# ScalarE in SyncE's place as the issuer of the next pair's graph loads

## The chip, the cores and the metric

One core of one Trainium2 chip (trn2). The metric is the device time of one execution in microseconds. Beside it stands a profiled execution, whose span runs from its first to its last instruction.

## The reference

Sixteen graphs `x` of 512 nodes and 256 features share one adjacency matrix. A gated graph network makes three steps, with the same matrix for both directions, and a residual and a layer norm follow:

```python
for _ in range(3):
    a_in  = jnp.einsum('nm,bmd->bnd', in_mat, h)
    a_out = jnp.einsum('nm,bmd->bnd', out_mat, h)
    av = jnp.concatenate([a_in, a_out], axis=-1)
    z  = sigmoid(_lin(av, w3_w, w3_b) + _lin(h, u3_w, u3_b))
    r  = sigmoid(_lin(av, w4_w, w4_b) + _lin(h, u3_w, u3_b))
    hv = tanh(_lin(av, w5_w, w5_b) + _lin(r * h, u5_w, u5_b))
    h  = (1.0 - z) * h + z * hv
return _layernorm(x + h, axis=-1)
```

## The kernel before

Everything runs on one core, in float32 products split into a head and a rest (three matmuls for one product: head x head, head x rest, rest x head). TensorE makes the products, ScalarE the sigmoids, the tanh and the casts that give the heads, VectorE the rests, sums, gating and statistics.

**Units.** One step of one graph is a unit, and two graphs (a pair, with parity 0 and 1) are worked on in turn: units 0, 2, 4 of a pair are the three steps of graph 0, units 1, 3, 5 those of graph 1. There are 8 pairs (PAIRS) of 6 units (UNITS), so 48 units; u counts all of them. The first and the last pair are written out, the six between are passes 1 to 6 of a loop, on each engine. The two units at the start use a plain aggregation (plain_aggregation), the others one with seven products of half-size blocks (block_aggregation).

**A unit on TensorE.** The aggregation, then twelve products of the state with u3 into ps_r (state_products, L476), then the update gate's products (w3, L490), the reset gate's (w4 less w3, added onto the same ps_r, L501, which waits for z_ready), the candidate's products with w5, and those with u5, which wait for rh_head and rh_rest.

**A unit on ScalarE** (L716): candidate (the tanh of the unit before), copies and casts of the aggregation (snap, chain_head, square_head; state_head, L671, casts the new state and waits for h_ready), then gate(u, 0) and gate(u, 1) (the sigmoids of the update gate, L708), then the sigmoids of the reset gate (L763). After the first of these, nodes_landed waits for the next unit's node rows, and first_nodes_head (L693) casts them. Then come rh_head (L774) and the casts of the sums of nodes.

**A unit on VectorE** (L1133): the new state h of the unit before, its transposition within blocks (transpose_blocks), the rests of the aggregation, the rest of the state; then, when hn has landed (hn_moved), first_sums_of_nodes (L879, L881), reset_state for both halves (L1044: r times h, waits for r_ready) with second_sum_of_nodes between them, reset_rest (rh_rest), and the rests of the nodes for the next unit. In unit 1 and unit 3 of a pair the statistics of a finished graph stand in it too, in unit 1 also the residual of one.

**SyncE issues every DMA.** In each unit send (L289) stores the two halves of the transposed state to DRAM (bounce, 256 KB each, L293) and brings them back in eight DMAs of 64 KB (L301) into hn, or into hn_ended in units 0 and 5. In unit 1 and unit 2 load_next (L281) follows it: the load of the next pair's graph of parity 0 or 1 into its own rows of x_all (512 KB, L265), and the load of the same graph in transposed form into xt (512 KB, L270), where that parity's part is free once h_ready shows that its first new state exists. In units 3 and 5 the results of the pair before are stored (L277). The rows in x_all are first read in unit 5 (parity 0) and in unit 0 of the next pair (parity 1).

SyncE works strictly in the order written, and so does every other engine; between engines there are only the semaphores.

Of the kernel before, what the change touches and what calls it, by code (L numbers as in the profile page):

```python
# [50 lines left out]
def gated_graph_resnorm(nc, B, N, D, x, x_t, adj_t, u3_t, w4_t, w3_t, w5_t, u5_t, biases, out):  # L51
    C = N // P
    K = D // P
    PAIRS = B // 2
    UNITS = 2 * STEPS
# [18 lines left out]
    with ExitStack() as ctx:  # L74
# [18 lines left out]
        x_all = sb("x_all", [P, B, C * D])  # L93
        xt = sb("xt", [P, 2, K, N])
# [51 lines left out]
        x_landed = [sem("x_even_landed"), sem("x_odd_landed")]  # L146
# [115 lines left out]
        @block.sync  # L262
        def _(sp):
            def load_x(pair, parity):
                sp.dma_start(x_all[:, bass.ds(2 * pair + parity, 1), :],  # L265
                             x[bass.ds(2 * pair + parity, 1), :, :].rearrange("b p f -> p b f"),
                             ).then_inc(x_landed[parity], 16)

            def load_xt(pair, parity):
                sp.dma_start(xt[:, parity, :, :],  # L270
                             xt_dram[bass.ds(2 * pair + parity, 1), :, :, :].rearrange("b p k n -> p (b k) n"),
                             ).then_inc(xt_landed[parity], 16)

            def store(pair, parity):

                sp.wait_ge(out_ready, 2 * pair + parity + 1)
                sp.dma_start(out[bass.ds(2 * pair + parity, 1), :, :].rearrange("b p f -> p b f"),  # L277
                             x_all[:, bass.ds(2 * pair + parity, 1), :],
                             ).then_inc(out_stored, 16)

            def load_next(pair, parity):  # L281

                sp.wait_ge(x_landed[parity], 16 * (pair + 1))
                load_x(pair + 1, parity)

                sp.wait_ge(h_ready, 2 * (UNITS * pair + parity + 1))
                load_xt(pair + 1, parity)

            def send(u, landing, residuals):  # L289

                for k in range(K):
                    sp.wait_ge(blocks_ready, K * (u - 1) + k + 1)
                    sp.dma_start(bounce[k], v[:, k, :]).then_inc(blocks_stored[k], 16)  # L293

                for k in range(K):
                    sp.wait_ge(blocks_stored[k], 16 * u)
                    if k == 0 and residuals is not None:

                        sp.wait_ge(y_ready, residuals)
                    for j in range(Q):  # L300
                        sp.dma_start(landing[E * j:E * (j + 1), :, k * HF:(k + 1) * HF], bounce_blocks[k][j]  # L301
                                     ).then_inc(hn_sent, 16)

            def unit(i, k_unit, first_pair=False, last_pair=False):
                if k_unit == 0:
                    if not first_pair:
                        send(UNITS * i + k_unit, hn_ended, 2 * i - 1)
                elif k_unit == UNITS - 1:
                    send(UNITS * i + k_unit, hn_ended, None if first_pair else 2 * i)
                else:  # L310
                    send(UNITS * i + k_unit, hn, None)
                if k_unit in (1, 2) and not last_pair:
                    load_next(i, k_unit - 1)
                if k_unit in (3, 5) and not first_pair:
                    store(i - 1, k_unit // 4)


            for c in range(C):
                sp.dma_start(adj_raw[:, c, :], adj_dram[:, c, :]).then_inc(adj_landed[c], 16)
                if c == 0:  # L320
                    load_x(0, 0)
            load_xt(0, 0)
            for w in names:
                sp.dma_start(w_raw[w].rearrange("p a k d -> p (a k d)"), w_dram[w]
                             ).then_inc(w_landed[w], 16)
                if w == "u3":
                    sp.dma_start(bias_raw[:, :, :].rearrange("p b k -> p (b k)"), biases
                                 ).then_inc(bias_landed, 16)
            load_x(0, 1)
            load_xt(0, 1)  # L330

            for k_unit in range(UNITS):
                unit(0, k_unit, first_pair=True)
            with sp.Fori(1, PAIRS - 1) as i:
                for k_unit in range(UNITS):
                    unit(i, k_unit)
            for k_unit in range(UNITS):
                unit(PAIRS - 1, k_unit, last_pair=True)

            store(PAIRS - 1, 0)  # L340
            for half in range(HALVES):
                part = slice(half * CH * D, (half + 1) * CH * D)

                if half:
                    sp.wait_ge(last_half_ready, CH)
                else:
                    sp.wait_ge(out_ready, B)
                sp.dma_start(out[B - 1, :, part], x_all[:, B - 1, part]).then_inc(out_stored, 16)

            sp.wait_ge(out_stored, 16 * (B - 1 + HALVES))  # L350
# [275 lines left out]
        def _(act):  # L626
# [32 lines left out]
            def square_head(u, k, half, summed):  # L659

                act.wait_ge(square_summed, squares_before(u) + summed)
                nc.scalar.copy(square(a_head, k, half), square(r, k, half)).then_inc(a_head_ready, 1)
# [22 lines left out]
            def nodes_landed(u, pair, parity, ended):  # L685

                if ended:
                    act.wait_ge(x_landed[parity], 16 * (pair + 1))
                else:
                    act.wait_ge(hn_sent, 16 * K * Q * u)  # L690
# [14 lines left out]
            def gate(u, o):  # L705
# [2 lines left out]
                nc.scalar.activation(z[:, o, :], ps_r[:, o, :], ACT.Sigmoid, bias=bias[:, 0, o:o + 1]  # L708
                                     ).then_inc(z_ready, 1)

            def last_scaled(c):

                return nc.scalar.activation(x_all[:, B - 1, c * D:(c + 1) * D], ps_turned[c], ACT.Identity,
                                            bias=offset[:, 1, c:c + 1], scale=rstd[:, 1, c:c + 1])

            def unit(i, k_unit, last_pair=False):  # L716
# [24 lines left out]
                else:  # L741
# [11 lines left out]
                    square_head(u, 0, 0, 2)  # L753
                    square_head(u, 1, 1, 1)
                    square_head(u, 1, 0, 3)
                for o in range(K):
                    gate(u, o)
                if very_first:
                    weight_head("w5")
                for o in range(K):  # L760

                    act.wait_ge(r_done, 2 * u + o + 1)
                    nc.scalar.activation(r[:, o, :], ps_r[:, o, :], ACT.Sigmoid, bias=bias[:, 1, o:o + 1]  # L763
                                         ).then_inc(r_ready, 1)
                    if o == 0 and very_first:
                        weight_head("u5")
                    if o == 0 and not very_first and not final:
                        whole = rows(pair, other) if ended else moved_rows
                        nodes_landed(u, pair, other, ended)
                        first_nodes_head(whole)  # L770
                for k in range(K):

# [522 lines left out]
```

## Time and profile before

| | |
|---|---|
| median of 3 runs | 916.78 us (916.54 to 917.17) |
| profiled execution | 916.19 us |
| its span | 914.0 us |
| TensorE busy | 905.6 us (99%) |
| VectorE busy | 777.4 us (85%) |
| ScalarE busy | 542.2 us (59%) |
| GpSimd busy | 28.5 us (3%) |
| mean DMA traffic | 85 GB/s, all but 28 of its packets on one queue |

Times in the rows are microseconds from the start of the span. In a timeline the bracket behind an instruction says how long its engine was idle before it and who ended that. Issuing instructions, which the profile lists under SPq for SyncE, are not counted as busy. A DMA share of 1 means that all 16 DMA engines were busy. PEclk is the granted TensorE clock as a share of full speed.

### The profile page before, as it was taken

What the parts mean: (1) busy time and instruction counts of PE and PEld (TensorE: products, weight loads), DVE (VectorE), ACT (ScalarE), POOL (GpSimd) and SP (SyncE); (2) the same over time, 40 slices, a digit from 0 to 9 for tenths busy, and PEclk for the clock granted to TensorE, in tenths of its full rate; (3) what the DMA queues carried; (4) which work ended last, traced back from release to release, by engine and by line L of the source; (5) the groups of instructions that cost most, each with busy time, mean ns of one, the idle gap of its engine ahead of it and who ended that gap; (6) DMA issues with size and microseconds to landing.
All of it is one profiled execution on the core that took longest, in us unless ns stands there. A gap on an engine that the chain in (4) does not pass through costs nothing.

```text
span 914.0 us, 15401 instructions
## 1 busy us (share of the span) xinstructions
PE 905.6 (99%) x4917; PEld 788.8 (86%) x4917; DVE 777.4 (85%) x1592; ACT 542.2 (59%) x1042; POOL 28.5 (3%) x42
## 2 busy tenths in 40 slices
PE   9999999999999999999999999999999999999997
PEld 7888888888888888888888888888888888888886
DVE  7988789887898888988889788888888888888886
ACT  5655566656665566656665666656655666556654
POOL 0000000000000000000000000000000000000001
PEclk9999999999999999999999999999999999999999
DMA  6322212332123211331113311233122421221212
GB/s 230 93 93 77 63 47 93 107 99 72 46 92 124 82 69 47 114 118 66 69 48 126 125 46 69 71 117 111 46 78 75 138 76 46 92 70 47 70 58 104
DMA packets 78252, 77.98 MB, mean 85 GB/s; under 512 B 8593, under 2 KB 56721, under 8 KB 78225
## 3 DMA queue, kind: packets, MB, share of 16 engines
q1 hardware_dynamic: 78224, 77.63, 25.7%
q8 instruction: 15, 0.25, 0.1%
q14 instruction: 13, 0.10, 0.0%
HBM read 44.57 MB, written 33.03 MB: 85 GB/s over the span
## 4 chain that ended last, share of the span: by engine, by line
PE 97%; DMA 1%; ACT 0%; DVE 0%; SPq 0%; POOL 0%; issue 0%; ACTq 0%; DVEq 0%; POOLq 0%
PE ps_r L481 14%; PE ps_r L400 10%; PE ps_r L399 10%; PE ps_r L401 10%; PE ps_v L399 9%; PE ps_v L400 9%; PE ps_v L401 9%; PE ps_agg L439 7%; PE ps_agg L446 7%; PE ps_agg L441 7%; PE ps_x L446 1%; PE ps_x L441 1%; PE ps_x L439 1%; DMA xt<-in_x_t 1%; PE ps_agg L405 1%; ACT x_all L814 0%
## 5 line engine op out<-in xcount | busy, mean ns | idle before, releaser
L708 ACT ACTIVATE z<-ps_r,bias 128x512 f32<-128x512 f32 x96 | 66.3, 690 | 148.5 <-PE ps_r L401 148.5
L399 PE MATMUL ps_r<-a_head,w_head 128*128 128x512 f32 x384 | 149.4, 389 | 0.0
L400 PE MATMUL ps_r<-a_rest,w_head 128*128 128x512 f32 x384 | 149.4, 389 | 0.0
L401 PE MATMUL ps_r<-a_head,w_rest 128*128 128x512 f32 x384 | 149.4, 389 | 0.0
L439 PE MATMUL ps_agg<-adj_head,hn_head 128*128 128x256 f32 x552 | 144.6, 285 | 0.0
L441 PE MATMUL ps_agg<-adj_rest,hn_head 128*128 128x256 f32 x552 | 143.0, 281 | 0.0
L446 PE MATMUL ps_agg<-adj_head,hn_rest 128*128 128x256 f32 x552 | 110.9, 283 | 0.0
L441 PEld LDWEIGHTS ps_agg<-adj_rest,hn_head 128*128 128x128 f32 x552 | 104.8, 190 | 1.8
L439 PEld LDWEIGHTS ps_agg<-adj_head,hn_head 128*128 128x128 f32 x552 | 104.0, 188 | 1.8
L657 ACT COPY rh<-ps_agg 128x256 f32<-128x256 f32 x184 | 68.8, 374 | 52.2 <-PE ps_agg L446 49.6
L763 ACT ACTIVATE r<-ps_r,bias 128x512 f32<-128x512 f32 x96 | 66.3, 690 | 39.9 <-PE ps_r L401 39.9
L446 PEld LDWEIGHTS ps_agg<-adj_head,hn_rest 128*128 128x128 f32 x552 | 85.4, 191 | 0.0
L399 PEld LDWEIGHTS ps_r<-a_head,w_head 128*128 128x128 f32 x384 | 72.1, 188 | 15.2 <-issue 0.2
L1044 DVE TENSOR_TENSOR rh<-r,ht 128x512 f32<-128x512 f32 x64 | 44.3, 692 | 48.2 <-ACT r L763 47.6
L401 PEld LDWEIGHTS ps_r<-a_head,w_rest 128*128 128x128 f32 x384 | 72.1, 188 | 15.0
L400 PEld LDWEIGHTS ps_r<-a_rest,w_head 128*128 128x128 f32 x384 | 72.1, 188 | 14.8
L645 ACT ACTIVATE v<-ps_v,bias 128x512 f32<-128x512 f32 x94 | 65.0, 691 | 32.3 <-PE ps_v L401 31.7
L481 PE MATMUL ps_r<-ht_head,u_head 128*128 128x512 f32 x192 | 75.3, 392 | 0.2 <-DVE u_rest L830 0.2
L481 PE MATMUL ps_r<-ht_rest,u_head 128*128 128x512 f32 x192 | 75.2, 392 | 0.0
L481 PE MATMUL ps_r<-ht_head,u_rest 128*128 128x512 f32 x192 | 74.7, 389 | 0.0
L399 PE MATMUL ps_v<-rh_head,u_head 128*128 128x512 f32 (+1 forms) x192 | 74.4, 388 | 0.0
L401 PE MATMUL ps_v<-rh_head,u_rest 128*128 128x512 f32 (+1 forms) x192 | 74.3, 387 | 0.0
(135 smaller groups left out, 1931.0 us busy)
## 6 DMA issues: line engine op xcount, KB each, us to landing
bounce<-v SPq DMA_DIRECT2D x94, 256.0 KB, 2.0
hn<-bounce SPq DMA_DIRECT2D x256, 64.0 KB, 2.0
x_all<-in_x SPq DMA_DIRECT2D x16, 512.0 KB, 3.7
xt<-in_x_t SPq DMA_DIRECT2D x16, 512.0 KB, 4.5
hn_ended<-bounce SPq DMA_DIRECT2D x120, 64.0 KB, 2.0
out<-x_all SPq DMA_DIRECT2D x15, 512.0 KB, 2.7
x_all<-in_w_t SPq DMA_DIRECT2D x3, 512.0 KB, 8.3
x_all<-in_adj_t SPq DMA_DIRECT2D x4, 256.0 KB, 5.4
```

What stands on the lines that cost most here:

```text
L399: nc.tensor.matmul(acc, lhs_head, rhs_head, start=first, stop=False, skip_group_check=joins)
L400: nc.tensor.matmul(acc, lhs_head, rhs_rest, start=False, stop=False, skip_group_check=joins)
L401: return nc.tensor.matmul(acc, lhs_rest, rhs_head, start=False, stop=last, skip_group_check=joins)
L439: nc.tensor.matmul(acc, hn_head[:, h, c, :], adj_head[:, a, c, :], start=c == 0 and not joins, stop=False, skip_group_check=joins)
L441: nc.tensor.matmul(acc, hn_head[:, h, c, :], adj_rest[:, a, c, :], start=False, stop=False, skip_group_check=joins)
L446: last = nc.tensor.matmul(acc, hn_rest[:, h, c, :], adj_head[:, a, c, :], start=False, stop=c == CH - 1, skip_group_check=joins)
L481: nc.tensor.matmul(ps_r[:, o, :], weights[:, k, o * P:(o + 1) * P], state[:, parity, k, :], start=n % 6 == 0, stop=n % 6 == 5)
L645: nc.scalar.activation(v[:, o, :], ps_v[:, o, :], ACT.Tanh, bias=bias[:, 2, o:o + 1]).then_inc(v_ready, 1)
L657: nc.scalar.copy(snaps[n], acc).then_inc(snap_ready, 1)
L708: nc.scalar.activation(z[:, o, :], ps_r[:, o, :], ACT.Sigmoid, bias=bias[:, 0, o:o + 1]).then_inc(z_ready, 1)
L763: nc.scalar.activation(r[:, o, :], ps_r[:, o, :], ACT.Sigmoid, bias=bias[:, 1, o:o + 1]).then_inc(r_ready, 1)
L1044: nc.vector.tensor_tensor(rh[:, k, :], r[:, k, :], h[:, k, :], ALU.mult).then_inc(rh_ready, 1)
```

## The change

ScalarE issues the loads of the next pair's graphs, in units 1 and 2 of each pair but the last, between its casts of the aggregation and the two sigmoids of the update gate. SyncE loses them; the state's moves (bounce, hn) and the results stay with it. In units 0 and 5 ScalarE's wait for the landed rows of x_all moves from behind the first sigmoid of the reset gate to ahead of it. The loads at the very start stay on SyncE.

```diff
--- before.py
+++ after.py
@@ -278,14 +278,6 @@
                              x_all[:, bass.ds(2 * pair + parity, 1), :],
                              ).then_inc(out_stored, 16)
 
-            def load_next(pair, parity):
-
-                sp.wait_ge(x_landed[parity], 16 * (pair + 1))
-                load_x(pair + 1, parity)
-
-                sp.wait_ge(h_ready, 2 * (UNITS * pair + parity + 1))
-                load_xt(pair + 1, parity)
-
             def send(u, landing, residuals):
 
                 for k in range(K):
@@ -301,7 +293,7 @@
                         sp.dma_start(landing[E * j:E * (j + 1), :, k * HF:(k + 1) * HF], bounce_blocks[k][j]
                                      ).then_inc(hn_sent, 16)
 
-            def unit(i, k_unit, first_pair=False, last_pair=False):
+            def unit(i, k_unit, first_pair=False):
                 if k_unit == 0:
                     if not first_pair:
                         send(UNITS * i + k_unit, hn_ended, 2 * i - 1)
@@ -309,8 +301,6 @@
                     send(UNITS * i + k_unit, hn_ended, None if first_pair else 2 * i)
                 else:
                     send(UNITS * i + k_unit, hn, None)
-                if k_unit in (1, 2) and not last_pair:
-                    load_next(i, k_unit - 1)
                 if k_unit in (3, 5) and not first_pair:
                     store(i - 1, k_unit // 4)
 
@@ -335,7 +325,7 @@
                 for k_unit in range(UNITS):
                     unit(i, k_unit)
             for k_unit in range(UNITS):
-                unit(PAIRS - 1, k_unit, last_pair=True)
+                unit(PAIRS - 1, k_unit)
 
             store(PAIRS - 1, 0)
             for half in range(HALVES):
@@ -707,6 +697,18 @@
                 act.wait_ge(z_done, 2 * u + o + 1)
                 nc.scalar.activation(z[:, o, :], ps_r[:, o, :], ACT.Sigmoid, bias=bias[:, 0, o:o + 1]
                                      ).then_inc(z_ready, 1)
+
+            def load_next(pair, parity):
+
+                act.wait_ge(x_landed[parity], 16 * (pair + 1))
+                act.dma_start(x_all[:, bass.ds(2 * (pair + 1) + parity, 1), :],
+                              x[bass.ds(2 * (pair + 1) + parity, 1), :, :].rearrange("b p f -> p b f"),
+                              ).then_inc(x_landed[parity], 16)
+
+                act.wait_ge(h_ready, 2 * (UNITS * pair + parity + 1))
+                act.dma_start(xt[:, parity, :, :],
+                              xt_dram[bass.ds(2 * (pair + 1) + parity, 1), :, :, :].rearrange("b p k n -> p (b k) n"),
+                              ).then_inc(xt_landed[parity], 16)
 
             def last_scaled(c):
 
@@ -753,12 +755,16 @@
                     square_head(u, 0, 0, 2)
                     square_head(u, 1, 1, 1)
                     square_head(u, 1, 0, 3)
+                if k_unit in (1, 2) and not last_pair:
+                    load_next(i, k_unit - 1)
                 for o in range(K):
                     gate(u, o)
                 if very_first:
                     weight_head("w5")
                 for o in range(K):
 
+                    if o == 0 and ended and not very_first and not final:
+                        nodes_landed(u, pair, other, ended)
                     act.wait_ge(r_done, 2 * u + o + 1)
                     nc.scalar.activation(r[:, o, :], ps_r[:, o, :], ACT.Sigmoid, bias=bias[:, 1, o:o + 1]
                                          ).then_inc(r_ready, 1)
@@ -766,7 +772,8 @@
                         weight_head("u5")
                     if o == 0 and not very_first and not final:
                         whole = rows(pair, other) if ended else moved_rows
-                        nodes_landed(u, pair, other, ended)
+                        if not ended:
+                            nodes_landed(u, pair, other, ended)
                         first_nodes_head(whole)
                 for k in range(K):
 
```

## Rows read from the trace of the kernel before

**Rows 1.** Section 1 of the page: busy time, share and instructions of each engine.
```profile
PE 905.6 (99%) x4917; PEld 788.8 (86%) x4917; DVE 777.4 (85%) x1592; ACT 542.2 (59%) x1042; POOL 28.5 (3%) x42
```

**Rows 2.** Busy time by stretch: length, each engine, PEclk, DMA share, GB/s.
```profile
125.00:237.00 112.00, 112.00 (x615) 97.86 (x614) 96.07 (x200) 67.08 (x130) 3.41 (x4) 1.00 0.26 85
```

**Rows 3.** Instructions of line 301: duration ns min/median/max, first and last start.
```profile
L301 SPq DMA_DIRECT2D hn<-bounce x256: 303/432/1678, 33.1 to 876.2; - x128
```

**Rows 4.** SyncE in order of time: start us, us, queue, line, operation, count.
```profile
37.40 0.43 SPq L265 DMA_DIRECT2D x_all<-in_x  x1
37.88 0.43 SPq L270 DMA_DIRECT2D xt<-in_x_t  x1
...
145.16 4.48 SPq L301 DMA_DIRECT2D hn<-bounce  x8
...
257.09 3.67 SPq L301 DMA_DIRECT2D hn<-bounce  x8
261.08 0.38 SPq L265 DMA_DIRECT2D x_all<-in_x  x1
261.65 0.40 SPq L270 DMA_DIRECT2D xt<-in_x_t  x1
```

**Rows 5.** ScalarE in order of time, unit at 255 us.
```profile
257.02 1.02 ACT L662 CAST a_head<-r 128x256 fp32r<-128x256 f32 x3 [0.16 <-DVE r L840]
260.59 0.69 ACT L708 ACTIVATE z<-ps_r,bias 128x512 f32<-128x512 f32 x1 [2.55 <-PE ps_r L401]
```

**Rows 6.** ScalarE and TensorE's weight loads in order of time, second unit.
```profile
35.30 1.05 ACT L682 CAST adj_head<-x_all 128x1024 fp32r<-128x1024 f32 x1 [2.03 <-DVE x_all L929]
36.73 0.69 ACT L708 ACTIVATE z<-ps_r,bias 128x512 f32<-128x512 f32 x1 [0.38 <-PE ps_r L401]
...
37.67 0.19 PEld L399 LDWEIGHTS ps_r<-a_head,w_head 128*128 128x128 f32 x1
```

**Rows 7.** VectorE in order of time, unit at 255 us.
```profile
262.34 0.42 DVE L879 TENSOR_TENSOR hn_sums<-hn 128x256 f32<-128x256 f32 x1
...
265.39 0.69 DVE L1044 TENSOR_TENSOR rh<-r,xt 128x512 f32<-128x512 f32 x1
```

**Rows 8.** All engines in order of time, unit at 143 us.
```profile
151.58 0.42 DVE L879 TENSOR_TENSOR hn_sums<-hn 128x256 f32<-128x256 f32 x1 [1.21 <-DMA hn<-bounce]
...
153.46 0.69 DVE L1044 TENSOR_TENSOR rh<-r,xt 128x512 f32<-128x512 f32 x1
...
154.07 1.47 DVE L830 TENSOR_TENSOR rh_rest<-rh,rh_head 128x512 fp32r<-128x512 f32 x2
...
155.70 0.19 PEld L399 LDWEIGHTS ps_v<-rh_head,u_head 128*128 128x128 f32 x1
```

**Rows 9.** Busy time by stretch, last two columns DMA share and GB/s.
```profile
259.20:262.20 3.00, 3.00 (x14) 2.46 (x14) 3.00 (x7) 0.94 (x2) 0.00 (x0) 1.00 0.53 136
262.20:265.20 3.00, 3.00 (x15) 2.49 (x14) 2.04 (x9) 2.17 (x4) 0.11 (x1) 1.00 0.90 337
147.30:151.30 4.00, 4.00 (x19) 3.33 (x18) 3.08 (x7) 1.38 (x2) 0.00 (x0) 1.00 0.57 139
...
54.60:58.10 3.50, 3.50 (x17) 2.91 (x16) 0.11 (x1) 1.38 (x2) 0.00 (x0) 1.00 0.61 143
166.00:170.20 4.20, 4.20 (x20) 3.50 (x19) 1.89 (x5) 1.55 (x3) 0.00 (x0) 1.00 0.46 102
37.50:38.90 1.40, 1.40 (x8) 1.17 (x7) 1.24 (x2) 0.69 (x1) 0.00 (x0) 1.00 0.74 139
```

**Rows 10.** VectorE in order of time, units at 31, 50 and 164 us.
```profile
38.93 0.42 DVE L879 TENSOR_TENSOR hn_sums<-hn 128x256 f32<-128x256 f32 x1 [0.19 <-DMA hn<-bounce]
...
41.54 0.69 DVE L1044 TENSOR_TENSOR rh<-r,xt 128x512 f32<-128x512 f32 x1 [0.33 <-ACT r L763]
...
60.18 0.69 DVE L1044 TENSOR_TENSOR rh<-r,ht 128x512 f32<-128x512 f32 x1 [0.28 <-ACT r L763]
...
172.11 0.69 DVE L1044 TENSOR_TENSOR rh<-r,ht 128x512 f32<-128x512 f32 x1 [0.21 <-ACT r L763]
```

## The prediction

> **What bounds the kernel now.** I read the busy shares first. TensorE is busy for 905.6 of the 914.0 us [rows 1], so the question is at once whether anything is left for the other engines to give or to take. The table by stretches answers it: in the window of 112 us of one pass of the loop (six units of 18.65 us) TensorE is busy for 112.00 us, at a granted clock of 1.00 of full speed, which is the 2.4 GHz level [rows 2]; the later passes read the same. TensorE has no idle time between the first unit and the last. The only idle time is in the start (before 13.2 us, not touched) and in the tail (after 905.8 us, not touched: the last pair loads nothing). So an edit to ScalarE's or SyncE's order can't take time away from the middle of the kernel. It can only add, by making TensorE wait. Everything below therefore asks: which of TensorE's inputs come closer to the moment at which it needs them?
>
> The profiled execution took 916.19 us with a span of 914.0; the median of the three runs is 916.78, 0.59 above it. I work out differences against the profiled execution and put their sum on the median.
>
> **Part 1: SyncE loses 28 issues.** One pair's loads are two for graph 0 (in the unit with index 1) and two for graph 1 (index 2), for seven pairs: 28 issues. On SyncE they take 0.38 and 0.40 us [rows 4] and stand behind the eight small DMAs that bring the state back (hn<-bounce): those run from 257.09 to 260.76, the loads go out at 261.08 and 261.65. SyncE's next work is the bounce of the following unit, a unit of 18.65 us after this one's. Nothing waits for SyncE there, so taking the loads off it gives nothing. Worth: 0.
>
> **Part 2: ScalarE gains 28 issues and 28 waits.** The waits hold nothing up: the x_landed count was reached some 70 us before, and the h_ready count is exactly the one that the cast of the second half of the state (L671) has just waited for in the same unit. The issues cost sequencer time on ScalarE. No row shows an issue on ScalarE. The nearest are SyncE's: 0.38, then 0.19 for the address and the wait, then 0.40 [rows 4]; with as much address work ahead of the first, some 1.16 us per unit. The place is good: ScalarE's casts of the aggregation end at 257.02 + 1.02 = 258.04, and the first sigmoid of the update gate starts at 260.59 after 2.55 us of idleness, for it waits for TensorE [rows 5]. 1.16 us goes into 2.55 with 1.4 to spare; an issue could cost twice what it does on SyncE and still be hidden. Without that cover the sigmoid would come later by what sticks out, and TensorE's reset gate, which waits for z, soon after it. Thirteen of the 14 units are of this kind: 0.
>
> The fourteenth is the second unit of the first pair, which runs the plain aggregation. There ScalarE casts adjacency sums until 35.30 + 1.05 = 36.35 and the sigmoid follows at 36.73, only 0.38 later [rows 6]. With constant addresses the two issues take 0.43 + 0.05 + 0.43 = 0.91, from 37.40 to 38.31 [rows 4]. The sigmoid then starts at 37.26 and ends at 37.95 instead of 37.42. TensorE's weight load for the reset gate stands at 37.67 and its matmul at 37.89 [rows 6]. So it waits 0.3 us, once. Bounds: 0, if ScalarE's sequencer issues while the cast before still runs, and 1.6, if the issue is one of the long ones: SyncE has single issues of up to 1.678 us among 256 [rows 3], and this would be ScalarE's first. I take 0.3, because the median issue is 0.4 and the long ones are rare.
>
> **Part 3: the loads move forward in time, into the state's way.** This is the part that can hurt. The loads used to stand behind the eight small DMAs in one queue. Now they go out at about 258.2 in the steady units, while the small ones are still being issued (to 260.76). All of them use the same DMA engines. First the margin. VectorE takes up the landed state at 262.34 in the unit of index 1, and its product for the second half of the reset state starts at 265.39 [rows 7]. In the same unit of the pass before, the state landed later, and VectorE ran without a gap from 151.58 to 153.46, 1.88 us, and just kept up [rows 8]. So in the steady unit the sums could start at 265.39 - 1.88 = 263.51, 1.17 us later than they do. After that there is almost nothing left: the last of rh_rest ends at 154.07 + 1.47 = 155.54 and TensorE's weight load for it stands at 155.70 [rows 8], 0.16 us. Margin: 1.17 + 0.16 = 1.33 us. The unit of index 2 is alike.
>
> Next, how late the state can come. From 259.2, when the first bytes of a load issued at 258.2 could move, the small DMAs still need 0.53 x 3.0 = 1.6 us of the engines (the share in the stretch to 262.2), and a pair of loads needs 0.90 x 3.0 = 2.7 us (the stretch after) [rows 9]. Even if every byte of the loads went first, all would be through at 259.2 + 4.3 = 263.5, 1.3 us later than 262.2 now. That is just inside the margin of 1.33. If the engines share their time evenly, the small DMAs, which ask for only half of it, are hardly late at all. So in the ten steady units (passes 2 to 6): 0, with a margin that may be down to nothing.
>
> In the first two pairs SyncE issues the state more slowly (4.48 us for eight at 145 us, against 3.67 [rows 4]), and the margin is smaller. The unit at 145 us: worst case 147.3 + 0.57 x 4.0 + 2.7 = 152.3 against 151.3, 1.0 late, with a margin of 0.16: up to 0.8 us of stall. The unit at 164: 166.0 + 0.46 x 4.2 + 2.7 = 170.6 against 170.2, margin 0.21 + 0.16: up to 0.1. The unit at 50: 54.6 + 0.61 x 3.5 + 2.7 = 59.4 against 58.1, margin 0.28 + 0.16: up to 0.9. The unit at 31: 37.5 + 0.74 x 1.4 + 2.7 = 41.2 against 38.9, margin 1.0 (41.54 less 1.62 of the same VectorE work, less 38.93) + 0.16: up to 1.2 [rows 9, 10]. Together 0 to 3.0 us. I take 0.3, near the lower end, since the small DMAs come at an even pace that leaves the engines about half free and can catch up.
>
> The Trainium skill ("DMA: Bandwidth & Descriptors", Queues, rings and completion order) has each DMA engine go round between the queues it has work for, packet by packet, which would lie between my two bounds; the second queue is not in any trace here. The same page (Issuing engines are not separate DMA queues) says that issuing from several engines saves only the sequencer's issue time, which by part 1 is worth nothing here.
>
> **Part 4: the wait for x_landed, ahead of the first reset sigmoid in units 0 and 5 of a pair.** It is passed long before in either place. 0.
>
> **Sum.** 0.3 + 0.3 = 0.6 us: 916.78 + 0.6 = 917.4.
>
> **The rivals.** (a) The state comes too late in every loading unit: slower. Mechanism: SyncE's remaining small issues are held up while ScalarE issues (0.38 + 0.40, some 0.8 us) and the loads go first at the engines (1.3 us). It decides from 1.33 us of lateness. At full strength each of the ten steady units loses 1.3 + 0.8 - 1.33 = 0.77 us, 7.7 together, and the four early ones their 3.0 and up to 0.8 each: 13.9, that is 930.7; at half strength some 7, 924. For it speaks that the margin after VectorE's chain is only 0.16 us and that the worst sum comes within 0.03 us of the limit. Against it: the engines are half free while the small DMAs run [rows 9], so both extremes have to come together. The Trainium skill ("Perfetto Trace Analysis", DMA Instruction, HWDGE) has one descriptor generator shared by the two issuing sequencers under a lock, with the wait counted into the issue. By that rule SyncE's issues would be stretched as in this rival, a result that no row here shows or excludes.
> (b) Issuing costs more on ScalarE than on SyncE: one long first issue at 36.4 us gives +1.6, 918.4; only an issue pair over 2.7 us would cost in each unit, which is more than three times SyncE's.
> (c) The change shows no effect at all: the loads are hidden in both places, the first unit's issues run under the cast. 916.8.
> (d) Faster: TensorE would have to run its products closer than now. They are spaced alike in every unit, whether loads move beside them or not, so only scatter remains.
>
> **How the numbers follow.** Forecast (0.6 us, from 0 to 1.8 and at its bounds to 3.3) 0.62; (c) 0.10; (b) 0.07; (a) 0.17; (d) 0.04. About 0.2% (1.8 us) is what a measurement of this kernel tells from no change: faster by more 0.04; within it the forecast, (c) and most of (b), 0.77; slower (a) with 0.17 and the upper bounds of the forecast with 0.02, 0.19. The range of 8 in 10 runs from 916.3 (the runs before are 0.6 apart) to 920.5, the sum of the early units' worst cases and the first unit's 0.3 (3.3) with some of (a).
>
> **What would show each step.** Right: ScalarE's idle time before the first sigmoid still ends by TensorE; two DMA queues, the new one with some 14 MB and 28 issues of about 0.4 us; the small DMAs in the steady units still 3.67 us for eight; VectorE's sums start between 262.3 and 263.5 in their unit; TensorE busy 112.00 of 112.00. Wrong: small DMAs of more than 0.46 us each, VectorE's wait for hn above 41.5 us in total by more than 14, a new wait of TensorE for rh_rest or z, or a pass of the loop longer than 111.9 us.

## The result, and the profile after

The changed kernel takes 937.09 us (median of 5, 936.26 to 938.89) against 916.79 (916.54 to 917.22): ratio 1.0223, 95% interval 1.0212 to 1.0234. The forecast was 917.4 in a range to 920.5. It is 20.3 us slower, far outside the range, where next to nothing was forecast.

The page of the changed kernel: span, busy times, DMA queues.

```profile
span 936.1 us, 15391 instructions
...
PE 912.5 (97%) x4917; PEld 788.1 (84%) x4917; DVE 774.7 (83%) x1592; ACT 543.7 (58%) x1042; POOL 27.5 (3%) x42
...
q1 hardware_dynamic: 72400, 62.95, 21.0%
q10 hardware_dynamic: 5824, 14.68, 4.8%
```

TensorE's 99% [rows 1] have become 97%. The loads stand on a second queue, 14.68 MB in 28 issues, as the change says. The changed kernel's waits name the chain (engine, line, whom it waited for: us in total, times, longest). VectorE's wait for the landed state was 41.5 us before and is 78.3 now; the first product with the reset state had no idle time ahead of it before and now has 15.3 us:

```profile
DVE hn_sums L886 <- DMA hn<-bounce: 78.3, 31, 6.0
...
PEld ps_v L389 <- ACT rh_head L781: 20.8, 14, 2.3
...
ACT hn_head L683 <- DMA hn<-bounce: 17.9, 14, 2.2
...
PE ps_v L389 <- ACT rh_head L781: 15.3, 14, 1.9
```

Fourteen times TensorE waits for rh_head, and there are fourteen units with loads. One of them in full, pass 2, unit 1, the same unit as in [rows 4, 5, 7]. It begins 9.20 us later than there (the bounce at 264.25 instead of 255.05). ScalarE with its issues (ACTq), in order of time:

```profile
266.72 0.37 ACTq L704 DMA_DIRECT2D x_all<-in_x  x1
266.83 0.40 ACT L652 CAST a_head<-r 128x256 fp32r<-128x256 f32 x1
267.19 0.42 ACTq L709 DMA_DIRECT2D xt<-in_x_t  x1
269.78 0.69 ACT L698 ACTIVATE z<-ps_r,bias 128x512 f32<-128x512 f32 x1 [2.54 <-PE ps_r L391]
...
272.50 0.69 ACT L769 ACTIVATE r<-ps_r,bias 128x512 f32<-128x512 f32 x1 [0.67 <-PE ps_r L391]
273.88 0.62 ACT L683 CAST hn_head<-hn 128x512 fp32r<-128x512 f32 x1 [0.69 <-DMA hn<-bounce]
274.40 0.69 ACT L769 ACTIVATE r<-ps_r,bias 128x512 f32<-128x512 f32 x1
```

SyncE in the same unit:

```profile
264.25 1.66 SPq L285 DMA_DIRECT2D bounce<-v  x2
266.29 3.68 SPq L293 DMA_DIRECT2D hn<-bounce  x8
```

VectorE, and TensorE's weight load for the first product with the reset state:

```profile
273.88 0.43 DVE L886 TENSOR_TENSOR hn_sums<-hn 128x256 f32<-128x256 f32 x1 [2.38 <-DMA hn<-bounce]
...
275.76 0.68 DVE L1051 TENSOR_TENSOR rh<-r,xt 128x512 f32<-128x512 f32 x1
```

```profile
277.16 0.19 PEld L389 LDWEIGHTS ps_v<-rh_head,u_head 128*128 128x128 f32 x1 [1.04 <-ACT rh_head L781]
```

The DMA engines in that unit (last two columns: busy share, GB/s), then the bytes of each queue from 268.2 to 271.5 (packets, MB, share of the 16 engines; q10 is ScalarE's, q1 SyncE's):

```profile
268.20:271.50 3.30, 3.30 (x16) 2.73 (x15) 3.30 (x7) 1.05 (x2) 0.00 (x0) 1.00 1.00 348
271.70:272.95 1.25, 1.25 (x7) 1.05 (x6) 0.00 (x0) 0.58 (x2) 0.00 (x0) 1.00 1.05 183
273.10:273.90 0.80, 0.80 (x6) 0.64 (x5) 0.02 (x1) 0.11 (x2) 0.00 (x0) 1.00 0.00 0
```

```profile
q10 hardware_dynamic: 394, 0.98, 82.6%
q1 hardware_dynamic: 362, 0.17, 17.6%
```

Read from the top: the two issues take 0.37 and 0.42 us and are over at 267.61, long before the sigmoid at 269.78; its idle time is 2.54 us as before. SyncE issues its eight pieces in 3.68 us as before. Nothing is late yet. But from 268.2 to 271.5 the engines move 348 GB/s, 1.15 MB in all: 0.98 MB of the pair of loads and only 0.17 MB of the pieces, 52 GB/s where the pieces alone had moved at some 137. Then the engines work off the rest of the pieces, at 183 GB/s until 272.95; the last packet is through at 273.10, and the state is seen as landed at 273.88. That is 264.68 on the clock of the kernel before, where it had landed by 262.34 [rows 7]: 2.34 us late. ScalarE waits for it between its two reset sigmoids (0.69 us, and the second sigmoid moves from +1.36 to +1.90 us behind the first), VectorE waits 2.38 us with both halves of r times h queued behind, and TensorE's weight load for the reset state, due at 276.16, comes at 277.16.

In sum over the program: ScalarE's first cast of x_all rows (unit 5 of the first pair) is at 118.10 instead of 114.64 us, the one that opens pass 2 at 254.48 instead of 245.23, the one that opens the last pair at 827.10 instead of 804.89. So the four loading units of the first pair and pass 1 lose 9.25 us, the ten of passes 2 to 6 lose 12.96, 1.3 each; together 22.2, against 22.1 between the two spans. The unit shown is one of the mildest. Set against the first update sigmoid of their unit, VectorE's sums start 2.3 to 3.6 us later than before in the ten steady units, and TensorE's weight load 1.0 to 2.0 us.

In the four early units the same weight loads come 1.4, 2.1, 1.9 and 2.2 us late, 7.6 together. Some 1.5 of the remaining 1.7 us have another cause. In pass 1, unit 2, TensorE stood idle for 1.89 us until 181.30, and right after it the granted clock fell to 0.50, the 1.2 GHz level, for 3.4 us (column behind the engines: PEclk):

```profile
181.50:184.90 3.40, 3.40 (x9) 2.62 (x9) 2.68 (x6) 1.84 (x4) 0.00 (x0) 0.50 0.00 0
```

The kernel before has no such stretch between its first unit and its tail. Of the five timed executions the two with a mean granted clock of 0.996 and 0.997 took 938.34 (the profiled one) and 938.89 us, the three at 0.998 took 936.26 to 937.09. So the stalls alone cost some 20 us, and in some executions the clock adds to them.

### The profile page after: what moved, and what is told of

It is laid out like the page before. It is cut to its first block, busy times and chain, and to the rows that moved or that the text cites. A ratio compares the mean times of both kernels' runs of the same rounds, so it can differ in the third digit from the quotient of the medians.

```text
span 936.1 us, 15391 instructions
## 1 busy us (share of the span) xinstructions
PE 912.5 (97%) x4917; PEld 788.1 (84%) x4917; DVE 774.7 (83%) x1592; ACT 543.7 (58%) x1042; POOL 27.5 (3%) x42
## 3 DMA queue, kind: packets, MB, share of 16 engines
q10 hardware_dynamic: 5824, 14.68, 4.8%
## 4 chain that ended last, share of the span: by engine, by line
PE 67%; DVE 11%; DMA 10%; SPq 5%; issue 5%; ACT 2%; DVEq 0%; POOL 0%; ACTq 0%; POOLq 0%
PE ps_r L471 10%; DMA hn<-bounce 7%; PE ps_r L391 7%; PE ps_r L390 7%; PE ps_r L389 7%; PE ps_v L389 6%; PE ps_v L390 6%; PE ps_v L391 6%; PE ps_agg L429 5%; PE ps_agg L436 5%; PE ps_agg L431 5%; SPq L293 5%; DMA bounce<-v 3%; DVE hn_rest L837 2%; DVE v L976 2%
## 5 line engine op out<-in xcount | busy, mean ns | idle before, releaser
L389 PE MATMUL ps_v<-rh_head,u_head 128*128 128x512 f32 (+1 forms) x192 | 77.2, 402 | 15.3 <-ACT rh_head L781 15.3
L886 DVE TENSOR_TENSOR hn_sums<-hn 128x256 f32<-128x256 f32 x32 | 13.6, 425 | 78.3 <-DMA hn<-bounce 78.3
```

Source lines behind the costliest of these rows:

```text
L389: nc.tensor.matmul(acc, lhs_head, rhs_head, start=first, stop=False, skip_group_check=joins)
```

## The experiments

The theory (A) after this reading: the loads get to the DMA engines ahead of the state's pieces, these pile up, and everything that stands in order behind the wait for hn is late. The rivals: (B) issuing on ScalarE, or a second queue, costs by itself; (C) the moved wait in units 0 and 5. Each run is timed against the kernel before on the same chip.

**The loads behind the landed state.** ScalarE still issues all 28, but after the cast of the node rows.

```diff
-                if k_unit in (1, 2) and not last_pair:
-                    load_next(i, k_unit - 1)
                 for o in range(K):
                     gate(u, o)
...
                         first_nodes_head(whole)
+                        if k_unit in (1, 2) and not last_pair:
+                            load_next(i, k_unit - 1)
```

> The changed kernel, but ScalarE issues the two loads behind the cast of the landed node rows (between the two sigmoids of the reset gate), so that the state's eight pieces have landed before a byte of a load moves. Theory A (the loads overtake the state's pieces at the DMA engines): the time goes back to 916.5 to 917.6 us, TensorE has no wait for rh_head. Rival B (issuing on ScalarE costs by itself, whatever else is in flight): some 1.2 us of issues now stand right ahead of the second reset sigmoid, so it would stay at 930 us or above. Rival C (the moved wait in units 0 and 5): stays at 937.

Measured: 916.63 against 916.62 us, ratio 0.9999 (0.9990 to 1.0009). ScalarE in pass 2, unit 1:

```profile
264.06 0.35 ACTq L704 DMA_DIRECT2D x_all<-in_x  x1
264.37 0.61 ACT L683 CAST hn_head<-hn 128x512 fp32r<-128x512 f32 x1
264.51 0.40 ACTq L709 DMA_DIRECT2D xt<-in_x_t  x1
265.14 0.69 ACT L767 ACTIVATE r<-ps_r,bias 128x512 f32<-128x512 f32 x1 [0.16 <-PE ps_r L391]
```

The issues (0.35 and 0.40 us) run beside the sigmoid and the cast, and the second reset sigmoid keeps its 1.36 us behind the first. The whole loss is gone with the same issues on the same engine and queue. B and C fall for this place.

**The moved wait alone**, in the kernel before.

```diff
+                    if o == 0 and ended and not very_first and not final:
+                        nodes_landed(u, pair, other, ended)
                     act.wait_ge(r_done, 2 * u + o + 1)
...
-                        nodes_landed(u, pair, other, ended)
+                        if not ended:
+                            nodes_landed(u, pair, other, ended)
```

> The kernel before with one thing of the change: the wait for the landed rows of x_all in units 0 and 5 stands ahead of the first reset sigmoid. A and B: 916.8 within 0.6. C: up to 937.

916.75 us against 916.62, ratio 1.0000 (0.9989 to 1.0010). C is out.

**The issues without the bytes.** The kernel before, and ScalarE issues two small DMAs at the place of the change.

```diff
+            def small_loads(pair, parity):
+                for n in range(2):
+                    act.dma_start(scrap[:, bass.ds(4 * pair + 2 * parity + n, 1), :],
+                                  biases[:, 0:2].rearrange("p (b f) -> p b f", b=1)).then_inc(scrap_landed, 16)
...
+                if k_unit in (1, 2) and not last_pair:
+                    small_loads(i, k_unit - 1)
                 for o in range(K):
                     gate(u, o)
...
```

> The kernel before, loads on SyncE as they were, and beside them ScalarE issues two DMAs of 8 bytes in each of 128 partitions at the place where the change puts its loads: the same number of issues and descriptors at the same moment on the second queue, without the bytes. A: 916.8 to 917.8, no wait of TensorE. B (issue time, a descriptor generator held by the other sequencer, a second queue as such): most of the 20 us, 930 to 937; then SyncE's eight issues take over 4 us in the steady units.

916.57 us, ratio 0.9999 (0.9989 to 1.0010). ScalarE, then SyncE's eight pieces, in pass 2, unit 1:

```profile
257.73 0.38 ACTq L715 DMA_DIRECT2D scrap<-in_biases  x1
258.24 0.38 ACTq L715 DMA_DIRECT2D scrap<-in_biases  x1
```

```profile
257.38 3.66 SPq L303 DMA_DIRECT2D hn<-bounce  x8
```

Two issues of 0.38 us at the changed kernel's place, SyncE's pieces 3.66 us: a second queue and its issues cost nothing. It takes the bytes. (Packets on the second queue were fewer here, 4,032 against the changed kernel's 5,824, so the number of descriptors was near the real one and not the same.)

**One queue, loads in front.** The kernel before, SyncE issues the loads between the bounce and the eight pieces.

```diff
                     sp.dma_start(bounce[k], v[:, k, :]).then_inc(blocks_stored[k], 16)
+                if between is not None:
+                    between()
...
-                    send(UNITS * i + k_unit, hn, None)
-                if k_unit in (1, 2) and not last_pair:
-                    load_next(i, k_unit - 1)
+                    loads = k_unit in (1, 2) and not last_pair
+                    send(UNITS * i + k_unit, hn, None, (lambda: load_next(i, k_unit - 1)) if loads else None)
```

> The kernel before, with SyncE itself issuing the two loads behind the two bounce DMAs and ahead of the eight pieces that bring the state back: one queue, loads in front. A, if it is the moment that counts and not the second queue: slower than the change, since all of the pieces stand behind 1 MB (2.7 us of engines) and the issues take 1.0 us of SyncE: lateness 2.7 to 3.7 less 1.33 of margin, 14 units, 936 to 950. A, if what hurts is the sharing between two queues: about 1.0 us late only (the issues run while SyncE would wait for the bounce to be stored), 917 to 920. B and C: 916.8.

935.24 us against 916.62, ratio 1.0202 (1.0182 to 1.0223), a little below the 936 to 950 of the first reading and far from the other two. SyncE, then ScalarE's cast of the node rows, in pass 2, unit 1:

```profile
262.45 1.66 SPq L293 DMA_DIRECT2D bounce<-v  x2
264.43 0.36 SPq L265 DMA_DIRECT2D x_all<-in_x  x1
264.97 0.39 SPq L270 DMA_DIRECT2D xt<-in_x_t  x1
265.49 3.71 SPq L304 DMA_DIRECT2D hn<-bounce  x8
```

```profile
272.05 0.62 ACT L695 CAST hn_head<-hn 128x512 fp32r<-128x512 f32 x1 [0.66 <-DMA hn<-bounce]
```

The bounce is 7.40 us later than in the kernel before, so the state lands at 272.05 - 7.40 = 264.65, within 0.03 us of the changed kernel's 264.68. The loss needs neither ScalarE nor a second queue; both kernels have 1 MB at the engines before the pieces are through. The close agreement itself is chance in part: here the loads go out 1.98 us behind the bounce (2.47 in the changed kernel), and their issues delay the pieces, which start 3.04 us behind the bounce instead of 2.04. What two queues change at equal times is not separated by this run.

**Half of the bytes**, once the load of x_all (4 KB packets), once that of xt (2 KB packets) on ScalarE; the other stays on SyncE behind the pieces.

```diff
             def load_next(pair, parity):
                 act.wait_ge(x_landed[parity], 16 * (pair + 1))
                 act.dma_start(x_all[:, bass.ds(2 * (pair + 1) + parity, 1), :],
...
-                act.wait_ge(h_ready, 2 * (UNITS * pair + parity + 1))
-                act.dma_start(xt[:, parity, :, :],
...
```

> The changed kernel with half of the bytes moved: ScalarE issues the load of x_all (512 KB, 4 KB to a packet) at its place, SyncE the load of xt behind the eight pieces as before. Theory A with its price per byte: the engines have 1.35 us of load in front, about the margin, so the steady units lose nothing and the first two pairs 0 to 1 us each: 917 to 919.5. If the lateness came from there being two busy queues at all, and not from the amount: over half of the 20 us, above 927.

> The other half: ScalarE issues the load of xt (512 KB, 2 KB to a packet), SyncE that of x_all behind the pieces. By bytes the same as the run with x_all alone, 917 to 919.5. If a large packet of a load makes the state's packets of 512 bytes wait in turn, packets of 2 KB cost less lateness in each turn but there are twice as many of them: the same again. Above 927 only if two queues as such are the cause.

x_all alone: 919.45 us against 916.16, ratio 1.0036 (1.0024 to 1.0049). xt alone: 923.00, ratio 1.0074 (1.0054 to 1.0095), above its expectation. Half the bytes cost 3.3 and 6.8 us, together half of 20: the rest is hidden in the margin. The engines in the run with x_all alone, pass 2, unit 1, and the waits of both runs, x_all first:

```profile
261.50:263.25 1.75, 1.75 (x9) 1.44 (x9) 1.75 (x3) 0.14 (x1) 0.00 (x0) 1.00 0.87 318
263.75:265.25 1.50, 1.50 (x8) 1.23 (x8) 1.08 (x4) 0.74 (x2) 0.00 (x0) 1.00 1.16 194
```

```profile
DVE hn_sums L889 <- DMA hn<-bounce: 59.8, 31, 4.8
...
PEld ps_v L396 <- ACT rh_head L784: 3.4, 6, 0.9
```

```profile
DVE hn_sums L889 <- DMA hn<-bounce: 63.1, 31, 4.7
...
PEld ps_v L396 <- ACT rh_head L784: 6.8, 13, 1.0
```

While the load moves the engines carry 318 GB/s, afterwards 194 GB/s at a share above 1: the piled-up pieces. With x_all alone the four early units account for most of the loss: TensorE's weight load comes 2.1 us late there in all, and 0.7 us in the ten steady units. The load of xt, with twice as many packets of half the size, cost twice as much. Whether the packets are the reason is open for this pair of runs, since the two loads also differ in which of them SyncE keeps.

**Packets as short as the state's.** The run with x_all alone, its load cut into two DMAs of 512-byte stretches.

```diff
...
+                for t in range(2):
+                    act.dma_start(
+                        x_all[:, bass.ds(2 * (pair + 1) + parity, 1), :].rearrange("p b (a t f) -> p (b a) t f", t=2, f=128)[:, :, t, :],
+                        x[bass.ds(2 * (pair + 1) + parity, 1), :, :].rearrange("b p (a t f) -> p (b a) t f", t=2, f=128)[:, :, t, :],
+                        ).then_inc(x_landed[parity], 16)
...
```

> The run with x_all alone on ScalarE, but its load cut into two DMAs of 512-byte stretches, as long as the state's own. If the engines take turns packet by packet, an equal share falls to the state and it comes less late than with 4 KB packets: 916.5 to 918. If only the engines' total work counts, 1,024 packets of 512 bytes cost about 2.5 us of engines instead of 1.35 (the state's pieces moved at 210 GB/s when they piled up in the changed kernel), so the state is up to 1.1 us later than with 4 KB packets and up to 0.7 us are lost in each of 14 units: 920 to 928.

927.54 us, ratio 1.0124 (1.0104 to 1.0144): 8 us worse than with 4 KB packets, for the same bytes. Its waits:

```profile
DVE hn_sums L891 <- DMA hn<-bounce: 68.0, 31, 5.1
...
PEld ps_v L396 <- ACT rh_head L786: 11.4, 14, 1.7
```

With equal packets the pieces had a larger share of the bytes: in pass 2, unit 1, 0.14 MB of pieces moved beside 0.48 MB of load (262.5 to 265.0), against 0.04 beside 0.50 with 4 KB packets (261.0 to 263.0). They were later all the same: VectorE's sums start 4.73 us behind the first update sigmoid, against 3.41 with 4 KB packets and 1.75 in the kernel before. The number that counts is the time that the engines need for all that is there, and 512-byte stretches need more of it. Part of this may be longer issues, 0.60 and 0.57 us on ScalarE, with SyncE's eight pieces at 3.99 us in the same unit against 3.71 with 4 KB packets; the run does not separate the two.

**A little later.** The issues behind the two update sigmoids.

```diff
-                if k_unit in (1, 2) and not last_pair:
-                    load_next(i, k_unit - 1)
                 for o in range(K):
                     gate(u, o)
+                if k_unit in (1, 2) and not last_pair:
+                    load_next(i, k_unit - 1)
```

> The changed kernel with ScalarE's issues behind the two sigmoids of the update gate instead of ahead of them, 3 to 4 us later. The last piece of the state has been issued by then (4.5 us ahead of the first reset sigmoid in the changed kernel's trace), so its packets are mostly through: theory A gives 916.5 to 918. A cost of issuing on ScalarE would now lie ahead of the reset sigmoids and stay: 925 or more.

916.53 us against 916.16, ratio 1.0003 (0.9993 to 1.0012). Two instructions further down the whole loss is gone. (The last piece had been issued 2.5 us ahead of the first reset sigmoid in the changed kernel's trace, from 269.97 to 272.50, and not 4.5.) The place is not free of risk: in the profiled execution, at 918.34 us the slowest of the ten, SyncE's eight issues in the first pair's unit 2 took 5.12 us, from 51.90 to 57.02, so the loads issued at 56.71 and 57.10 met the last pieces, and TensorE's first weight load for the reset state waited 2.0 us.

**The way from the late state to TensorE.** In units 1 and 2 the wait for hn, its cast and its sums go behind the reset state, on ScalarE and on VectorE; once in the changed kernel, once in the kernel before. VectorE's part:

```diff
+                late = k_unit in (1, 2) and not last_pair
...
-                else:
+                elif not late:
                     hn_moved(u)
-                first_sums_of_nodes(whole)
+                if not late:
+                    first_sums_of_nodes(whole)
...
-                second_sum_of_nodes(u, whole)
+                if not late:
+                    second_sum_of_nodes(u, whole)
                 reset_state(u, 1, h)
                 reset_rest(u, 0)
                 reset_rest(u, 1)
+                if late:
+                    hn_moved(u)
+                    first_sums_of_nodes(whole)
+                    second_sum_of_nodes(u, whole)
                 third_sum_of_nodes(u, whole)
```

> The changed kernel, loads on ScalarE at their place, but in units 1 and 2 the work on the landed state (ScalarE's wait and cast of it, VectorE's wait and sums) stands behind the reset state's casts and rests instead of ahead of them. The state may then land 2.4 us late without holding r times h up. If the 20 us pass through the two in-order queues (r times h and its casts stand behind the wait for hn): 917 to 921, with no wait of TensorE for rh_head, and the same as the next run. If the late state hurts in another place (the loads slow TensorE or the bounce, or the next unit starts late): 930 or more.

> The control: the same reordering in the kernel before. The moved work is 0.7 us of sums and one cast of 0.6 us, nearer to the next unit's first product: 916.8 to 920. Its difference to the run with the loads on ScalarE is what the loads cost once nothing is queued behind the wait for hn: within 1 us if that queueing is the whole way, 10 us and more if not.

Changed kernel 925.51 us, kernel before 925.61, against 916.25: ratios 1.0099 (1.0082 to 1.0116) and 1.0100 (1.0083 to 1.0117). The reordering costs 9.3 us by itself, more than the 4 that I allowed, so both times miss their ranges; the difference between them is what the pair was made for. Their waits, the changed kernel's first, and behind each the time from issue to landing of SyncE's eight pieces in pass 2, unit 1:

```profile
PEld ps_agg L429 <- ACT rh L647: 6.9, 28, 0.3
...
PEld ps_v L389 <- ACT rh_head L782: 1.5, 2, 1.3
...
DMA to landing us min/median/max: 1.9/4.4/5.2
```

```profile
PEld ps_agg L439 <- ACT rh L657: 6.8, 28, 0.3
...
PEld ps_v L399 <- ACT rh_head L775: 1.0, 1, 1.0
...
DMA to landing us min/median/max: 1.9/2.0/2.2
```

TensorE's wait for rh_head is nearly gone in both, and a wait in the next unit's aggregation has come with the reordering, in both alike. The pieces still land late with the loads beside them (a median of 4.4 us against 2.0), but with nothing queued behind the wait for hn the loads cost nothing more (-0.1 us). So no slowing of TensorE, of the bounce or of other work by the loads reaches the time, as far as this order of the work shows it. The 20 us pass through what stands in order behind the wait for hn.

**Another hole.** The same 28 loads on ScalarE at the start of units 2 and 3, behind the tanh, where nothing of the state is in flight.

```diff
                 if not very_first:
                     candidate(u)
+                if k_unit in (2, 3) and not last_pair:
+                    load_next(i, k_unit - 2)
...
-                if k_unit in (1, 2) and not last_pair:
-                    load_next(i, k_unit - 1)
```

> The changed kernel, but ScalarE issues the same 28 loads at the start of units 2 and 3 (behind the tanh of the unit before), in the stretch of some 3 us in which nothing of the state is in flight: 1 MB then moves in 2.7 us ahead of the bounce. If only the meeting with the state's pieces costs: 916.3 to 917.5. If a load next to the bounce or the issue on ScalarE costs as well: 920 or more.

922.02 us against 916.25, ratio 1.0063 (1.0046 to 1.0080): not the 916.3 to 917.5 of the meeting alone, but the range of the other reading. ScalarE at the start of a unit in pass 2 and a weight load of TensorE, then the same copy in the kernel before:

```profile
271.49 0.35 ACTq L704 DMA_DIRECT2D x_all<-in_x  x1
271.94 0.40 ACTq L709 DMA_DIRECT2D xt<-in_x_t  x1
272.46 0.66 ACT L647 COPY rh<-ps_agg 128x256 f32<-128x256 f32 x2 [0.46 <-PE ps_agg L436]
```

```profile
272.88 0.19 PEld L429 LDWEIGHTS ps_agg<-adj_head,hn_head 128*128 128x128 f32 x1 [0.38 <-ACT rh L647]
```

```profile
270.82 0.37 ACT L657 COPY rh<-ps_agg 128x256 f32<-128x256 f32 x1
```

VectorE's total wait for hn was 39.9 us, as before the change. The loss is in another place: the issues, 271.49 to 272.34, stand right ahead of the first copies of the aggregation (rh<-ps_agg). In the kernel before the first copy has no idle time ahead of it and starts 0.71 us behind the second half of the tanh; now it starts 1.15 us behind it, once the issues are over, and TensorE waits for the copy, 0.38 us at this weight load; 5.8 us over 14 units is 0.41 each. (The bracket puts the copy's 0.46 us down to TensorE, whose product had long been there in the kernel before.) Here the issue does cost, because its cover is missing.

## Why the prediction was wrong

**What bounds the kernel, part 1 and part 4: right.** Nothing could be gained, and the moved wait costs nothing (916.75).

**Part 2, the issues on ScalarE: right where it said hidden, wrong in the fourteenth unit.** They take 0.37 and 0.42 us (0.38 and 0.40 forecast) and are hidden. They begin earlier than I put them: at 266.72, which is 257.52 on the clock of the kernel before and not 258.2, while the casts run until 267.23, for the sequencer runs ahead of the engine. In the first pair's second unit they run from 35.15 to 36.05, beside the cast of the sums, and the sigmoid follows at 36.59, 0.39 us behind the cast as before. The term was 0.3 us and is 0, its lower bound. The last run shows what the same issues cost without cover: 0.4 us a unit.

**Part 3 is the step that failed, and twice.** The first failure is the upper bound of the lateness, 1.3 us, which carried the sentence on the ten steady units: 0. Measured 2.34 in the unit shown, and up to 3.6 in the others. The 1.04 us between 1.3 and 2.34 have three parts. First, the last byte: 263.5 was forecast, and it moved at 273.10 - 9.20 = 263.90, 0.4 later. The small pieces cost more engine time once they pile up, and I had taken it from the stretch in which they came one by one. The kernel before, pieces one by one, and the stretch behind the last of them:

```profile
258.00:261.75 3.75, 3.75 (x19) 3.09 (x17) 3.75 (x8) 0.73 (x2) 0.00 (x0) 1.00 0.47 137
261.90:262.10 0.20, 0.20 (x3) 0.16 (x2) 0.20 (x2) 0.15 (x1) 0.00 (x0) 1.00 0.00 0
```

A share of 0.47 at 137 GB/s would make 290 GB/s at full share. Piled up they moved at 183 in the changed kernel and at 194 with x_all alone, at shares of 1.05 and 1.16. Second, the zero: I counted from 262.2, the start of the loads' stretch, but the pieces are through by 261.9 in the kernel before: 0.3. Third, the time from the last byte to VectorE's start: 0.44 us before (261.90 to 262.34), 0.78 now (273.10 to 273.88), 0.34 more, for which the sum had no place. With the right zero alone the worst case would have been 1.6 us against a margin of 1.33, and the ten steady units would not have been forecast at 0.

The second failure is the value that I took between the bounds. I wrote that the pieces ask for half of the engines and can catch up. They can't: during 3.3 us the engines moved 348 GB/s, 0.98 MB of loads and 0.17 MB of pieces, and the rest of the pieces came after. What was measured lies at the worst case or beyond it, in the steady units as in the first ones (7.6 us of waits in four units, where 0 to 3.0 were given and 0.3 taken). The margin of 1.33 us was right for this unit: 2.34 - 1.33 = 1.01, and the weight load was 1.00 late; over the ten steady units the lateness less the stall is 1.15 to 1.6 us. That a stall can also lower TensorE's clock had no term in the sum; in the profiled execution it was worth 1.5 us.

**The rivals.** (a) is what happened, with a chance of 0.17. One of its two causes was right, the loads first at the engines. The other, SyncE's issues held up by some 0.8 us, was small. In the unit shown the eight issues took 3.68 us. In four of the ten steady units they took 3.84 to 4.06, where the kernel before has 3.66 to 3.68 in all ten; the longest, in pass 3:

```profile
400.32 4.06 SPq L293 DMA_DIRECT2D hn<-bounce  x8
```

Beside the small issues they took 3.66 to 3.68 again. With at most 0.4 us from this cause and 1.3 from the other, (a) would by its own account have come to 0.4 us a steady unit at most. Its 13.9 us at full strength were still too few for 20.3. (b), (c) and (d) fell.

**The two rules.** The Trainium skill ("DMA: Bandwidth & Descriptors", Queues, rings and completion order) has each DMA engine take the queues that have work in turn, packet by packet. The trace agrees in so far as both queues moved bytes in the same 3.3 us, 0.98 and 0.17 MB; what makes up one turn it does not show, and the pieces came beyond my upper bound all the same. The Trainium skill ("Perfetto Trace Analysis", DMA Instruction, HWDGE) has the descriptor generator shared under a lock, with the wait counted into the issue. The trace agrees in part: SyncE's eight issues were stretched by up to 0.4 us beside the large loads, and not at all in the unit shown or beside the small ones. The rule gave the right sign, and a small part of the amount.

## What to carry to other kernels

A load that is wanted 70 us later is no harmless filler if it goes out while a small, urgent transfer is under way: it matters what is in flight at the engines, not which queue or which instruction stands ahead. When bounding how late a transfer can come, add up the engine time of all that is there, with small packets at the rate that they reach when piled up, take the time from the last byte to the consumer's start on both sides of the comparison, and if the result exceeds the margin, take the worst case as the forecast. And place each issue twice: once for its engine (is there idle time ahead of the next instruction?), once for the transfers it meets; the place behind the update sigmoids passes both tests, the change's fails the second, and the start of the next unit the first.

## What the runs showed that I had not expected

- ScalarE's sequencer issues a DMA while the instructions ahead of it still run: 0.5 us before the end of the casts in the changed kernel.
- Transfers of 512-byte pieces ran at 183 to 194 GB/s at a full share when piled up, against 318 to 348 for stretches dominated by 2 and 4 KB packets. Why they slow down so, from a rate that would make 290 one by one, is open.
- From the last byte moved to the consumer's start 0.44 us passed in the kernel before and 0.78 us with the loads beside the pieces.
- SyncE and ScalarE issuing at the same time stretched SyncE's eight issues by 0 to 0.4 us beside loads of plain shape, by 0.3 beside the load in 512-byte stretches, whose own issues took 0.60 us, and not at all beside the small ones.
- After 1.89 us without work TensorE's granted clock fell to the 1.2 GHz level for 3.4 us.
